# Values of a windowed attention: projected per pixel and fetched as tiles, in place of transposed input windows

## The edit

- The values are computed for each pixel by `values`: a float32 matmul for two padded image rows at a time (124 pixels x 96 channels), scaled by a power of two (`v_bound`, `v_turn`); ScalarE copies four of them to float16 and VectorE subtracts for the low part. The seven steps stand between products of the convolution.
- Transfers store the image of values to DRAM, copy it there into strips of 10 columns, and fetch it as one tile of 100 window positions x 28 blocks x 192 (high and low) a chunk, in a ring of 5 buffers.
- The window transposes, their copies and subtractions, and the strips in SBUF are gone. The sums of a chunk come in three groups of 10, 9 and 9 blocks, each evicted whole.
- `ph` holds the transposed output projection alone, with the rows of the other heads zero.
- The last two softmax units are taken before the first chunk and in its first groups, and the Gram work of a chunk one step later. Of the spins (matmuls without a use) that stand between these steps, 27 are left of 36.

```diff
-VR = 6
...
-ZG = 4
-ZSUB = [(0, 2), (2, 4), (4, 6), (6, 7)]
-STRIPS = 5
-PREP = (0, 1, 8, 9, 10, 2, 3, 4, 5, 6, 7)
-PREP_SLOTS = ((0, 1), (0, 2), (0, 3), (0, 4), (1, 1), (1, 2), (1, 3), (1, 4), (2, 0), (2, 1), (2, 2))
+ZSUB = ((0, 10), (10, 19), (19, 28))
+ZG = len(ZSUB)
+VC = 2 * C
+RING = 5
+PREP_SLOTS = ((0, 1), (0, 2), (1, 1), (1, 2), (1, 3), (1, 4), (2, 0), (2, 1))
+NPREP = len(PREP_SLOTS)
...
-AV = (("value_sum", 0, 0), ("windows", 0, 2), ("windows", 0, 3), ("project", 1), ("tok_split", 2),
-      ("value_sum", 0, 1), ("tok_n", 2), ("residual", 1), ("windows", -1, 0), ("value_sum", 0, 2), ("tok_t", 1),
-      ("value_sum", 0, 3), ("windows", -1, 1), ("gram", 2))
-ONCE = {0: [("soft_max", UNITS - 2)], 1: [("soft_exp", UNITS - 2)], 2: [("probs", UNITS - 2)],
-        3: [("soft_max", UNITS - 1)], 4: [("soft_exp", UNITS - 1)], 6: [("probs", UNITS - 1), ("strip", 5)],
-        8: [("strip", 6)]}
+AV = (("value_sum", 0, 0), ("gram", 3), ("tok_split", 2), ("value_sum", 0, 1), ("project", 1), ("tok_n", 2),
+      ("residual", 1), ("value_sum", 0, 2), ("tok_t", 1))
+ONCE = {1: [("soft_exp", UNITS - 2), ("soft_exp", UNITS - 1)], 4: [("probs", UNITS - 2), ("probs", UNITS - 1)]}
...
-    early = {(0, 0): [("w", HALF), ("qk", 0, 1), ("comb", TWO), ("xf", 0, 1)], (0, 1): [("xf", 0, 2)], (0, 2): [("xf", 0, 3)], (0, 5): [("xf", 1, 0)],
-             (1, 0): [("xf", 1, 1)], (1, 5): [("xf", 2, 0)], (2, 0): [("xf", 2, 1)]}
-    late = {(0, 0): [("comb", MTWO)], (0, 1): [("comb", ONE), ("strip", 0)], (0, 2): [("comb", MONE), ("bias",), ("strip", 1)],
-            (0, 3): [("raw", 1, 1)], (0, 4): [("raw", 1, 3)], (1, 1): [("xf", 1, 2)], (1, 3): [("xf", 1, 3), ("raw", 2, 1)],
+    early = {(0, 0): [("w", HALF), ("qk", 0, 1), ("comb", TWO), ("xf", 0, 1)], (0, 1): [("xf", 0, 2)], (0, 2): [("xf", 0, 3)], (0, 5): [("values", 0), ("xf", 1, 0)],
+             (0, 6): [("values", 2)], (1, 0): [("values", 4), ("xf", 1, 1)], (1, 1): [("values", 6)], (1, 5): [("xf", 2, 0)], (2, 0): [("xf", 2, 1)]}
+    late = {(0, 0): [("comb", MTWO)], (0, 1): [("comb", ONE)], (0, 2): [("comb", MONE), ("bias",)],
+            (0, 3): [("raw", 1, 1), ("v_bound",)], (0, 4): [("raw", 1, 3), ("v_turn",)], (1, 0): [("values", 5)], (1, 1): [("xf", 1, 2)], (1, 3): [("xf", 1, 3), ("raw", 2, 1)],
             (1, 4): [("raw", 2, 3)], (2, 1): [("xf", 2, 2)], (2, 3): [("xf", 2, 3)],
-            (0, 5): [("strip", 2)], (0, 6): [("strip", 3)],
-            (2, 6): [("strip", 4)]}
+            (0, 5): [("values", 1)], (0, 6): [("values", 3)]}
...
-    out += [("turn", 0), ("windows", 0)]
-    out += [("evac", NH - 1, INF)]
     g = UNITS - 4
-    out += [("turn", 1), ("turn", 2), ("spin", 8), ("soft_max", g), ("soft_max", g + 1), ("spin", 8), ("soft_exp", g),
-            ("soft_exp", g + 1), ("turn", 3), ("spin", 6), ("probs", g), ("windows", 1), ("probs", g + 1),
-            ("windows", 2), ("spin", 7), ("turn", 4), ("windows", 3), ("turn", 5), ("windows", 4), ("spin", 7), ("windows", 5)]
-    for k in range(NCH + 2):
+    out += [("token_pads",), ("evac", NH - 1, INF), ("spin", 8), ("soft_max", g), ("soft_max", g + 1), ("spin", 8), ("soft_exp", g),
+            ("soft_exp", g + 1), ("spin", 6), ("probs", g), ("probs", g + 1), ("spin", 5), ("soft_max", g + 2), ("soft_max", g + 3)]
+    for k in range(NCH + 3):
...
-        strips = [sb(f"strip{t}", [CA, NB1 * SR * QW]) for t in range(STRIPS - 1)]
+        ring = [sb(f"ring{t}", [NQ if t < 2 else 2 * WP, CB, VC], F16) for t in range(3)]
+        v_dram = nc.dram_tensor("v_image", (HP, WP, VC), F16)
+        s_dram = nc.dram_tensor("v_strips", (NB1, HP, QW, VC), F16)
...
+        def value_t(n, low):
+            return ring[2][0:2 * WP, 4 * n:4 * (n + 1), low * C:(low + 1) * C]
+
+        def ring_filled(e, t):
+            e.wait_ge(ring_in[t % RING], 64 * (t // RING + 1))
...
+            e.wait_ge(const_ok, N_CONST)
+            zeros = exw[:, :, :].rearrange("p a b -> p (a b)").bitcast(F16)
+            edge = PAD * WP * VC
+            for o in (0, HP * WP * VC - edge):
+                e.dma_start(bass.AP(v_dram, o, [[edge // 93, 93], [1, edge // 93]]), zeros[0:93, 0:edge // 93])\
+                 .then_inc(border_in, 16)
+
+            e.wait_ge(v_lo, NCH)
+            for p0, p1 in ((0, 112), (112, 2 * WP)):
+                e.dma_start(bass.AP(v_dram, edge + p0 * VC, [[VC, p1 - p0], [2 * WP * VC, H // 2], [1, VC]]),
+                            ring[2][p0:p1, :, :]).then_inc(image_in, 16)
+            e.wait_ge(border_in, 16 * 2)
+            e.wait_ge(image_in, 16 * 2)
+            e.dma_start(bass.AP(s_dram, 0, [[HP * QW * VC, NB1], [QW * VC, HP], [1, QW * VC]]),
+                        bass.AP(v_dram, 0, [[T * VC, NB1], [WP * VC, HP], [1, QW * VC]])).then_inc(strips_in, 16)
+            e.wait_ge(strips_in, 16)
+            for t in range(NCH):
+                if t == 3:
+                    e.wait_ge(xf_ok, XF_OPS * (NH - 1) + XF_READY[INF])
+                elif t >= RING:
+                    e.wait_ge(z_mm, ZG * (t - RING + 1))
+                for br in range(2):
+                    for p0, p1 in ((0, 96), (96, NQ)):
+                        e.dma_start(ring[t % RING][p0:p1, br * NB1:(br + 1) * NB1, :],
+                                    bass.AP(s_dram, ((2 * t + br) * T * QW + p0) * VC, [[VC, p1 - p0], [HP * QW * VC, NB1], [1, VC]]))\
+                         .then_inc(ring_in[t % RING], 16)
...
-            def turn(q):
-                windows(q)
+            def v_turn():
+                e.wait_ge(vs_ok, 7)
+                e.wait_ge(wqk_ok, 3)
+                e.transpose(value_ps[0][0:CA, 0:C], s_value[:, 1, :], ident[0:C, 0:C]).then_inc(vt_pe, 1)
+
+            def values(n):
+
+                if n == 0:
+                    e.wait_ge(vt_ok, 1)
+                elif n == 3:
+                    e.wait_ge(wcl_ok, 2 * NP - 1)
+                else:
+                    e.wait_ge(v_lo, n if n < 3 else n - 1)
+                for k in range(4):
+                    o = (PAD + 2 * (4 * n + k)) * WP
+                    last = e.matmul(value_bank(n)[0:2 * WP, k * C:(k + 1) * C], xp[:, o:o + 2 * WP], wvt[:, :],
+                                    start=True, stop=True)
+                last.then_inc(v_mm, 1)
...
-                if g == UNITS - 1:
-                    e.wait_ge(al_ok, 2 * g)
-                elif g >= 2:
+                if g >= 2:
                     e.wait_ge(al_ok, 2 * g - 2)
+                elif g == 1:
+                    e.wait_ge(v_lo, NCH)
                 for x in range(T):
...
-                if g:
+                if g == 0:
+                    e.wait_ge(v_lo, NCH)
+                elif g < UNITS - 3:
                     e.wait_ge(al_ok, 2 * g - 1)
+                elif g == UNITS - 3:
+                    e.wait_ge(raw_ok, 4 * NH)
+                else:
+                    e.wait_ge(al_ok, 2 * g - 3)
                 for vy in range(2):
...
-            def windows(q):
-                t = q // 7
-                if q % 7 == 0:
-                    strip_wait(e, t)
-                if q == 0:
-                    e.wait_ge(raw_ok, 4 * NH)
-                elif q == 1:
-                    conv_released(e, NP * NH - 3)
-                elif q == 2:
-                    conv_released(e, NP * NH - 2)
-                else:
-                    e.wait_ge(vl_ok, q - 2)
-                for b in range(4):
-                    by, bx = (4 * q + b) // NB1 - 2 * t, (4 * q + b) % NB1
-                    o = (bx * SR + T * by) * QW
-                    last = e.transpose(win_ps[q % 3][0:NQ, b * CA:(b + 1) * CA],
-                                       strip_buf[t % STRIPS][:, o:o + NQ], ident[0:CA, 0:CA])
-                last.then_inc(win_ok, 1)
-
             def value_sum(zg):
                 t, sub = divmod(zg, ZG)
-                q0, q1 = 7 * t + ZSUB[sub][0], 7 * t + ZSUB[sub][1]
-                e.wait_ge(vl_ok, q1)
-                e.wait_ge(al_ok, 2 * UNITS if 4 * q1 > HB else 2 * UNITS - 4)
+                b0, b1 = ZSUB[sub]
+                if sub == 0:
+                    ring_filled(e, t)
+                e.wait_ge(al_ok, 2 * UNITS if t * CB + b1 > HB else 2 * UNITS - 4)
                 if zg >= 2:
                     e.wait_ge(z_ok, zg - 1)
+                elif zg == 1:
+                    conv_released(e, NP * NH - 3)
                 else:
-                    e.wait_ge(prep_ok, 11)
-                for q in range(q0, q1):
-                    for b in range(4):
-                        blk = 4 * q + b
-                        o = (blk - 4 * q0) * NH * T * T
-                        for n, (a, v) in enumerate(((ah, vh), (al, vh), (ah, vl))):
-                            last = e.matmul(z_ps[zg % 2][:, o:o + NH * T * T], v[:, q % VR, b, :],
-                                            a[0:NQ, blk, :], start=(n == 0), stop=(n == 2))
+                    e.wait_ge(prep_ok, NPREP)
+                v = ring[t % RING][0:NQ, :, :].rearrange("p b c -> p (b c)")
```

(150 more changed lines are left out.)

26 lines of the change are left out of this document (removed).

## The program it belongs to

```python
# x: (8, 96, 56, 56); layer 0, per image; NUM_HEADS 3, hd 32, WIN 7, PAD 3
qkv = einsum('oc,bchw->bohw', w_qkv, _gn(x)) + b_qkv
q, k, v = ...
attn = conv7x7(concat([q * hd**-0.5, k]), w_dm) + b_dm     # 49 outputs per head and pixel
attn = softmax(attn + bias_table, axis=2)                  # over the 49 positions of the window
v_pad = pad(v, 3)
vw = stack([v_pad[..., i // 7:i // 7 + H, i % 7:i % 7 + W] for i in range(49)], axis=3)
out = sum(vw * attn[:, :, None], axis=3).reshape(B, C, H, W)
x = x + einsum('oc,bchw->bohw', w_proj, out) + b_proj
# layer 1
t = to_tokens(x)
t = t + linear_attention(layer_norm(t))
t = t + quantised_ffn(layer_norm(t))
```

## Baseline

| What | Before |
| --- | --- |
| measured time, median of 3 runs | 295.89 us (295.66 to 296.27) |
| profiled execution, span of the slowest core | 292.8 us (cores: 290.8 to 292.8) |
| busy, share of the span: TensorE, VectorE, ScalarE, GpSimd | 87%, 71%, 45%, 24% |
| chain that ended last: TensorE, VectorE, ScalarE | 53%, 28%, 7% |
| TensorE busy from 205 to 229.5 us (24.5 us) | 24.50 us at granted clock 1.00 |
| VectorE and ScalarE busy in the same stretch | 18.88 and 16.50 us |
| TensorE busy from 70 to 80 us, in the convolution | 9.88 us of 10 |
| window transposes recorded, all 7 chunks | 196 |

### One profiled run, no edit

The page is one execution under the profiler, slowest core; times in us unless marked ns, Lnnn a source line. Parts: engine busy times, 40 slices in busy tenths (PEclk is TensorE's granted clock), DMA queues, the critical chain, the costliest instruction groups (busy, mean ns, idle before and its releaser), DMA issues.

```text
span 292.8 us, 5487 instructions; the slowest of 8 cores (290.8 to 292.8 us)
## 1 busy us (share of the span) xinstructions
PE 253.8 (87%) x2103; PEld 170.3 (58%) x2103; DVE 209.3 (71%) x469; ACT 132.5 (45%) x256; POOL 70.2 (24%) x102
## 2 busy tenths in 40 slices
PE   1977969899999599998799896989999998899982
PEld 0324546555666255775576475677888855467641
DVE  2686699954989768878688866567777852368762
ACT  0068133654661525232316345466666632058882
POOL 8602000211311111220204011023222242044642
PEclk9995888999999899999799997588999999999999
DMA  6830000000000000000000000000000000000112
GB/s 164 197 59 2 0 1 0 2 0 2 1 0 0 2 1 1 2 0 0 2 0 0 0 2 2 1 3 2 2 2 2 3 2 0 0 1 26 34 45 64
DMA packets 3681, 4.62 MB, mean 16 GB/s; under 512 B 2246, under 2 KB 3303, under 8 KB 3607
## 3 DMA queue, kind: packets, MB, share of 16 engines
q1 hardware_dynamic: 3656, 4.27, 5.9%
HBM read 3.07 MB, written 1.20 MB: 15 GB/s over the span
## 4 chain that ended last, share of the span: by engine, by line
PE 53%; DVE 28%; ACT 7%; issue 6%; POOL 2%; DMA 2%; POOLq 0%; DVEq 0%; ACTq 0%
PE bank L694 11%; PE bank L766 6%; PE bank L795 6%; PE bank L606 6%; PE bank L784 5%; PE bank L841 3%; DVE pl L1167 3%; DVE al L1304 2%; DVE exw L1295 2%; PE bank L846 2%; DMA x<-in_x 2%; DVE rx L1167 2%; PE bank L655 2%; DVE mx L1278 2%; PE bank L673 2%
## 5 line engine op out<-in xcount | busy, mean ns | idle before, releaser
L694 PE MATMUL bank<-qkh,wch 128*98 128x419 f16 x156 | 55.7, 357 | 0.1
L694 PE MATMUL bank<-qkl,wch 128*98 128x419 f16 x156 | 55.4, 355 | 0.0
L694 PE MATMUL bank<-qkh,wcl 128*98 128x419 f16 x156 | 55.1, 353 | 0.0
L573 POOL TENSOR_TENSOR qkl<-pl,qkh 128x465 f16<-128x465 f32 x18 | 19.5, 1085 | 108.4 <-ACT qkh L888 108.4
L1309 DVE TENSOR_TENSOR vl<-bank,vh 100x388 f16<-100x388 f32 x49 | 25.2, 557 | 11.5 <-ACT vh L888 11.3
L606 PE MATMUL bank<-x 96*128 96x512 bf16 x73 | 23.1, 470 | 6.6 <-DMA x<-in_x 6.6
L694 PEld LDWEIGHTS bank<-qkh,wch 128*98 128x98 f16 x156 | 20.2, 130 | 12.1 <-issue 3.1
L985 ACT ACTIVATE ex<-ex,sc 98x392 f32<-98x392 f32 x12 | 7.5, 623 | 40.3 <-DVE ex L1281 40.3
L694 PEld LDWEIGHTS bank<-qkh,wcl 128*98 128x98 f16 x156 | 20.2, 129 | 9.3
L841 PE MATMUL bank<-w1t 96*128 96x384 bf16 x116 | 25.1, 326 | 0.0
L694 PEld LDWEIGHTS bank<-qkl,wch 128*98 128x98 f16 x156 | 20.1, 129 | 7.8
(11 more groups left out here) (200 smaller groups left out, 528.5 us busy)
## 6 DMA issues: line engine op xcount, KB each, us to landing
out<-xo SPq DMA_DIRECT2D x7, 168.0 KB, 2.1
ah<-in_L_conv_w_dm SPq DMA_DIRECT2D x1, 600.2 KB
pl<-in_L_conv_w_dm SPq DMA_DIRECT2D x1, 600.2 KB, 12.7
x<-in_x SPq DMA_DIRECT2D x1, 504.0 KB, 5.7
x<-in_x SPq DMA_DIRECT2D x1, 336.0 KB, 6.3
x<-in_x SPq DMA_DIRECT2D x2, 168.0 KB, 7.0
ws<-in_L_ffn_W SPq DMA_DIRECT2D x2, 144.0 KB
ws<-in_L_conv_w_qkv SPq DMA_DIRECT2D x1, 108.0 KB
```

Of the source, the lines that this page charges most:

```text
L573: e.tensor_tensor(qkl[:, k, :], pl[:, k, :], qkh[:, k, :], ALU.subtract).then_inc(qk_lo, 1)
L694: last = e.matmul(conv_bank(gg), wt[:, weight(k, part), y * 2 * NO:(y + 1) * 2 * NO], rhs, start=(part == 0 and y == 0 and term == 0), sto ...
```

## Measured

Faster: a run takes 3.2% less time than it did.

The kernel after takes 286.67 us (286.13 to 287.05, four runs), 9.2 us less than before: a ratio of 0.968, 95% interval 0.967 to 0.970. The forecast was 281 us. The profiled execution spans 283.6 us (core 0, the slowest) against 292.8 us.

The account below looks back on a forecast made before the run. The prediction took TensorE to bound the kernel after the last convolution. From 295.9 us it took 24 off for the chunks and added 5.4 for projections, 2 for waits and 2 for stalls: about 281 us, range 268 to 295.

Parts of the forecast that it names:

- the removal: After the convolution: taking the window transposes off TensorE was to take 24 us off the path; faster had chance 0.85.
- the step: Between output matmuls of successive chunks: 8.05 us was to fall to 5.7 us, six steps taking about 35 instead of 50.5.
- the way to the first chunk: From the convolution to the first output matmul, before at 186.46 us: expected some 9 us sooner.
- what the convolution loses: In the convolution, TensorE full: 28 float32 projections were to add 5.4 us, and waits 2 us.
- waits on the copies and subtractions: In the convolution: waits on the extra copies and subtractions of the values were to add 2 us.
- the transfers: Value tiles from DRAM: 9 to 13 us each, the seven ending near 195 to 225 us against a need near 210.
- 2 us of stalls: In the chunks: 2 us added for tiles that arrive later than needed.
- slow transfers: Tile loads: pieces over 120 ns, a tile over 21 us, time about 315 us; slower had chance 0.13 overall.
- a tail: From the seventh output matmul to the end: its length was to stay the same.

## Review

### Why the prediction was right and where it was wrong

**What decided.** The kernel went from 295.9 to 286.7 us because TensorE no longer transposes input windows in the chunks, which it bound: before, it was busy for all of 24.5 us there. With the windows, their copies and their subtractions taken out of the kernel before, and nothing put in their place, it took 279.95 us. The change won 19.5 us after the convolution, and paid 9.4 us back in the convolution, where the values are now computed. With the value steps left out but all their transfers kept, the convolution's last product ended 7.5 us sooner and the kernel took 278 us.

**Right: faster, and by the removal.** The forecast had TensorE bound in the chunks and the transposes as the gain. The direction held, and 286.7 us lies in the range of 268 to 295.

**Wrong size: the step.** The forecast took the 2.4 us of transposes off a step of 8.05 us, rounded the rest to 5.7 us, and held all six steps to it. (Six times 5.7 us is 34.2 us, where it used 35, and its gains of 9 and 15.5 us make 24.5, where it used 24; little hangs on either.) The six steps gave 13.0 us, 15.5 by the forecast, but only three of them were of that kind: they went from 8.05 to 6.35 us, 1.7 us each. The first two gave 8.8 us together; before, work of the last softmax units stood in them, which the change moved ahead. The last step had no transposes before, and became 1.0 us longer. The transposes had also filled TensorE while it waited. Without them 0.16 us of idle time stands ahead of the output matmul, and its first matmul no longer starts while the sums ahead of it still run: its piece of the chain is 2.47 us against 2.26, though its six matmuls span about the same time (2.47 and 2.42 us). In the same way the token transposes have 0.54 us of the chain against 0.36. The cause of the first is a bank that the output matmul shares with the transposes for the Gram matmuls, which ScalarE must first copy out: with a bank of their own the step was 6.04 us, the last step 5.82 us, and the kernel took 283.8 us. The longer piece of the token transposes stands behind the residual on VectorE, which one group of sums no longer covers; that is read from the chain and was not tried.

**Wrong size: the way to the first chunk.** The forecast had the first output matmul 9 us sooner by the end of the convolution; it was 6.5 us. In the chain TensorE waits 1.7 us, until 183.10 us, for the eviction of a sum, which on ScalarE stands behind two exponentials of the last two softmax units; these had been moved ahead of that eviction, and the transposes of their probabilities (2.66 us) stand right before the first output matmul. That is a reading of the trace, not an experiment, and how the missing 2.5 us divide stays open.

**Wrong: what the convolution loses.** The forecast said that TensorE is full there, priced the projections at 5.4 us of its time, and added 2 us for waits on the copies and subtractions; the loss was 9.4 us. The projections took about their price (0.86 us of the chain for a step, 6.0 us for seven). The waits were the term that was too small, and they were the first limit: VectorE takes its instructions in the order of the list, and stood idle 7.1 us in front of value subtractions, waiting for ScalarE's copies, with the next head's transform and the softmax behind them. With the projections fed by bfloat16 halves, which took 0.24 us a step, and these waits left, only 1.6 us came back. Without the subtraction and the waits for it 4.0 us came back, and then TensorE was busy for all of 25 us and VectorE waited 4.78 us for it. Both edits together gave back 9.1 us, more than the sum; the convolution lasted 126.5 us, as before the change (126.7 us), and the softmax transposes of the second head stood where they had been (98.58 us against 98.71). So the two limits lie one below the other, and a busy share of TensorE near 100% showed only one of them. Whether VectorE's wait, TensorE's own wait for the subtraction (1.5 us at 80.5 us) or the seven 0.48 us subtractions weigh most in the 4.0 us was not tried apart. A smaller part of the loss goes with TensorE's clock: the cores of the kernel after spent 13.7 to 17.1 us of the convolution at the lower granted level (1.2 GHz), and seven of the eight of the kernel before spent 10.2 us. Between cores with 13.7 us in both kernels the convolution still differs by 8.3 us (127.2 and 135.5 us).

**Wrong the other way: the transfers.** The forecast added 2 us of stalls and named slow transfers as the way to a slower kernel. No wait of TensorE in the chunks is put down to a transfer, and with the bfloat16 projections and without the subtraction the convolution was as short as before while the transfers ran. The stretches of the kernel after with the tiles in flight (busy time of each engine, granted clock, share of the transfer engines, GB/s):

```profile
128.00:144.00 16.00, 16.00 (x102) 11.49 (x101) 13.38 (x22) 3.98 (x10) 4.29 (x4) 1.00 1.16 182
...
184.00:200.00 16.00, 15.78 (x258) 12.64 (x256) 7.55 (x30) 7.35 (x13) 2.47 (x5) 0.82 0.82 137
200.00:216.00 16.00, 15.46 (x259) 11.06 (x256) 7.34 (x32) 6.98 (x13) 5.46 (x8) 1.00 0.01 3
```

At 182 GB/s a tile of 1.08 MB (100 x 28 x 384 bytes) takes 5.9 us, about 34 ns for a piece on each of 16 engines; 9 to 13 us were forecast, from a mean of 76 ns over packets of all sizes. The trace of before had the better number: its 961 packets of 384 bytes took 31 ns on average. The last tiles are in by about 200 us, and the sums of the last chunk begin at 217.55 us. The rate did not set that end: the queue waited 16.9 us for the convolution and 20.8 us for sums to free its buffers. The Trainium skill, "DMA: Bandwidth & Descriptors", in Specifications, names 512 bytes as the smallest piece for full rate. The trace agrees: a piece of 384 bytes at 34 ns is 11 bytes a ns for each engine, and the 192 packets of 1792 bytes at the start of the kernel after took 115 ns on average, 16 bytes a ns. Here that cost fell where nothing waited for it.

**What the misses add up to.** The way to the first chunk (2.5 us), the steps (2.5 us), the convolution (2.0 us) and a tail 0.8 us longer all made the kernel slower than forecast; the 2 us for stalls, which did not come, covered a part of this by luck.

### What to carry to other kernels

Before the time of removed work is counted as won, look at which waits it covered: the next shared bank or buffer then stands bare; here a bank of its own for one of two users gave back 2.6 us. Work that is moved into another stage costs by its place in each engine's list as much as by its busy time: a subtraction placed too close behind its producer made VectorE stand here (7.1 us), and everything behind it in its list. When removing one suspect gives back little, remove two together before it is acquitted.

### What the runs showed of the hardware

- Pieces of 384 bytes from DRAM into SBUF moved at 182 GB/s on the slowest core while all eight loaded, about 34 ns for a piece on each of 16 engines (5.9 us x 16 / 2800). The mean of 76 ns over all packets of the queue before said little about them.
- The transfers, 16.6 MB instead of 4.3, slowed neither of the instructions compared: at granted clock 1.00 the convolution's matmuls of one kind took 342 ns with no transfer in flight (72 to 92 us) and 342 ns at 193 GB/s (128 to 140 us), and the subtractions of `al` took 558 ns before and 559 ns after.
